# One-core conditional residual kernel: the order of the set-up work, and where small transfers, spare products and bias additions stand

### Which function is being tuned?

```python
# x (16,512,512), cond (16,256); K = 30
U = (cond @ W_dec + b_dec).reshape(B, 513, 30)          # W_dec (256, 513*30)
param = einsum('bik,kj->bij', U, V)                      # V (30, 512)
x = x + einsum('bsd,bde->bse', x, param[:, :-1]) + param[:, -1:]
styles = cond @ (affine_w / 16).T + affine_b             # (16, 512)
d = rsqrt(sum((weight[None] * styles[:, None])**2, axis=2) + 1e-8)
y = einsum('blc,oc->blo', x * styles[:, None], weight) * d[:, None]
x = x + clip(y + bias, -256, 256)
```

### What does the change do?

It does the following, all in or around the set-up:

- `v_mat` is loaded behind chunk 0 and `b_dec` and the last columns of W_dec behind chunk 7, on SP's queue, instead of at the start on ScalarE's (ACT's).
- The style products stand ahead of the transposes of W.
- 13 products of the identity with itself, whose results nobody reads, stand where PE waits.
- Tile 0 of batch 0 stands ahead of chunk 0, and the further tiles ahead of later chunks; tile 0 goes to another PSUM bank, so that `xt_ps` can still hold x; tile 3 of batch 1 stands behind chunk 7 with the turns inside it.
- x of batch 1 is loaded ahead of chunk 4 rather than chunk 5.
- The product for U's last row (16 columns) stands behind tile 3 of batch 1, and `product_h(2)` ahead of `product_h(1)`.
- ACT copies the `va` rows out of PSUM and POOL scales them by d (before, VectorE (DVE) did both in one operation); POOL also scales the eighth early tile, and its eight late bias additions are spread over eight steps of the loop. The `va_stat` subtractions on DVE come behind `make_x1(2, 1)`.

```diff
 # SP
             for q in range(CHUNKS):
-                if q == 5:
+                if q == 4:
                     eng.dma_start(x_in[1][:, :, :], x_v[1]).then_inc(x_loaded[1], 16)
                 load_dec(q)
+                if q == 0:
+                    eng.wait_ge(zeroed, 2)
+                    for g in range(4):
+                        eng.dma_start(v_raw[g * GR:g * GR + K, :], v_mat).then_inc(v_loaded, 16)
...
+            eng.dma_start(bdec_col[:, :, :], ...).then_inc(bdec_loaded, 16)
+            eng.dma_start(dec_last[:, :, :], ...).then_inc(last_loaded, 16)
 # PE
+            def keep_busy(bank, products):
+                for n in range(products):
+                    eng.matmul(bank[:, 0:P], ident[:, :], ident[:, :], start=True, stop=True)
+            keep_busy(xt_ps[:, CT - 1, :], 4)
             eng.wait_ge(affine_loaded, 16)
...
+            keep_busy(xt_ps[:, CT - 1, :], 2)
+            eng.wait_ge(setup_act, 3)
+            (the style products, from behind W)
+            keep_busy(xt_ps[:, CT - 1, :], 1)
             eng.wait_ge(weight_loaded, 16)
...
+            keep_busy(y_ps[0], 6)
...
 # transpose_x, batch 0: bank c waits for the square of W's tile c
+                    if b == 0:
+                        eng.wait_ge(setup_act, 8 + c)
...
 # the order on PE, before
-  transpose_x(0) make_u(0) [squares] [last row] make_u(1) first_tile(0) make_u(2) [V]
-  first_tile(1) make_u(3) first_tile(2) make_u(4) first_tile(3) [va] transpose_x(1)
-  make_u(5) second_tile(0) make_u(6) second_tile(1) make_u(7) second_tile(2, turns)
-  transpose_x(2) product_h(0) product_h(1) product_h(2) second_tile(3) add_rank(2)
 # and after
+  transpose_x(0) first_tile(0) make_u(0) [squares] first_tile(1) make_u(1) [V] first_tile(2)
+  make_u(2) first_tile(3) make_u(3) transpose_x(1) [va] second_tile(0) make_u(4)
+  second_tile(1) make_u(5) second_tile(2) make_u(6) make_u(7) second_tile(3, turns)
+  [last row] transpose_x(2) product_h(0) product_h(2) product_h(1) add_rank(2)
 # ACT, batch 0: the split of x first, the copies between
-            keep_xt(0)
-            for c in range(CT):
-                split_early_x(0, c)
+            split_early_x(0, 0)
+            for c in range(1, CT):
+                split_early_x(0, c)
+                keep_xt(0, range(c - 1, c))
+            keep_xt(0, range(CT - 1, CT))
 # POOL
+            eng.tensor_tensor(va_rows[0], va_rows[0], d_all[0][:, :], ALU.mult).then_inc(va_scaled, 1)
...
-            for b, t in LATE:
-                eng.tensor_tensor(late_y[b][t], late_y[b][t], bias_all[:, :], ALU.add)...
+                late_bias(b - EARLY)      # one at the end of each loop step
```

More of the change, by code:

```diff
@@ L181, in build @@
         second_y_kept = sem("second_y_kept")
-        second_y_scaled = sem("second_y_scaled")
+        late_h_done = sem("late_h_done")
+        va_scaled = sem("va_scaled")
         late_y_scaled = sem("late_y_scaled")
@@ L195, in build, with first_bank @@
         late_stored = sem("late_stored")
+        def first_bank(t):
+            return y_ps[1][:, :] if t == 0 else xt_ps[:, t, :]
         block = ctx.enter_context(nc.Block())
@@ L240, in _ @@
                         eng.dma_start(d_dram[:, g * P:(g + 1) * P], d_rows[g * BG:g * BG + B, :]).then_inc(d_stored, 16)
+            eng.dma_start(bdec_col[:, :, :], b_dec[0:C * K].rearrange("(t p k) -> p t k", p=P, k=K))\
+                .then_inc(bdec_loaded, 16)
+            eng.dma_start(dec_last[:, :, :], dec_v[:, :, C * K:(C + 1) * K]).then_inc(last_loaded, 16)
             eng.wait_ge(d_stored, 16 * 4)
@@ L244, in _ @@
                 eng.dma_start(d_all[b][:, :], d_dram[b].partition_broadcast(P)).then_inc(d_loaded[b], 16)
+            eng.wait_ge(setup_pe, 4 + CT)
+            eng.dma_start(x_in[0][:, :, :], x_v[2]).then_inc(x_loaded[0], 16)
             eng.dma_start(bias_all[:, :], bias.partition_broadcast(P)).then_inc(bias_loaded, 16)
-            eng.wait_ge(setup_pe, 3 + CT)
-            eng.dma_start(x_in[0][:, :, :], x_v[2]).then_inc(x_loaded[0], 16)
             eng.wait_ge(xt_done, CT * EARLY)
@@ L258, in _ @@
             eng.wait_ge(late_y_scaled, NT)
-            eng.wait_ge(setup_dve, 16)
+            eng.wait_ge(va_scaled, 1)
             eng.dma_start(d_all[0][:, :], d_dram[2].partition_broadcast(P)).then_inc(d_loaded[0], 16)
@@ L270, in _ @@
                             .then_inc(late_stacked[b], 16)
-            eng.wait_ge(late_y_scaled, 2 * NT - 1)
-            eng.wait_ge(second_y_scaled, 1)
-            eng.wait_ge(setup_dve, 17)
+            eng.wait_ge(late_y_scaled, 2 * NT)
+            eng.wait_ge(va_scaled, 2)
             eng.dma_start(d_all[1][:, :], d_dram[3].partition_broadcast(P)).then_inc(d_loaded[1], 16)
@@ L320, in _ @@
             eng.dma_start(affb_rows[:, :], affine_b.rearrange("(t p) -> t p", p=P)).then_inc(affb_loaded, 16)
-            eng.dma_start(dec_last[:, :, :], dec_v[:, :, C * K:(C + 1) * K]).then_inc(last_loaded, 16)
             eng.wait_ge(zeroed, 1)
@@ L333, in _ @@
                 .then_inc(setup_act, 1)
[L334 to L337, removed]
             for m in range(MT):
@@ L344, in _ @@
             for c in range(CT):
-                eng.wait_ge(setup_pe, 4 + c)
+                eng.wait_ge(setup_pe, 5 + c)
                 eng.activation(w_hi[:, c, :], xt_ps[:, c, :], ACT.Identity).then_inc(setup_act, 1)
             for c in range(CT):
-                eng.wait_ge(setup_dve, 1 + c)
+                eng.wait_ge(setup_dve, 3 + c)
                 eng.activation(w_sq[:, c, :], xt_ps[:, c, :], ACT.Square).then_inc(setup_act, 1)
@@ L354, in keep_xt @@
                     eng.wait_ge(xt_done, CT * b + c + 1)
+                    if b == 0:
+                        eng.wait_ge(xm_lo_done, c + 1)
                     eng.activation(xt_at(b, c), xt_ps[:, c, :], ACT.Identity).then_inc(xt_kept, 1)
@@ L358, in stack_h @@
                 n = b - EARLY
-                eng.wait_ge(h_done, b + 1)
+                eng.wait_ge(h_done, n + 1)
                 for g in range(4):
@@ L391, in keep_first_y @@
                 eng.wait_ge(y_done, t + 1)
-                eng.activation(y[:, t, :], xt_ps[:, t, :], ACT.Identity).then_inc(first_y_kept, 1)
+                eng.activation(y[:, t, :], first_bank(t), ACT.Identity).then_inc(first_y_kept, 1)
             def keep_second_y(t):
@@ L398, in keep_second_y @@
                 eng.activation(late_y[1][t], xt_ps[:, t, :], ACT.Identity).then_inc(second_y_kept, 1)
-            keep_xt(0)
-            eng.wait_ge(setup_dve, 5)
-            for c in range(CT):
+            eng.wait_ge(setup_dve, 1)
+            split_early_x(0, 0)
+            for c in range(1, CT):
                 split_early_x(0, c)
+                keep_xt(0, range(c - 1, c))
+            keep_xt(0, range(CT - 1, CT))
+            keep_first_y(0)
+            keep_rows(0)
             eng.wait_ge(setup_dve, 7)
             eng.activation(inv[:, :], var[:, :], ACT.Sqrt).then_inc(setup_act, 1)
-            keep_rows(0)
+            keep_first_y(1)
+            keep_rows(1)
             eng.wait_ge(v_loaded, 16 * 4)
             eng.activation(v_stat[:, :], v_raw[:, :], ACT.Identity).then_inc(setup_act, 1)
-            keep_rows(1)
-            keep_first_y(0)
-            eng.wait_ge(setup_pe, 11)
+            eng.wait_ge(setup_pe, 10)
             for c in range(CT):
@@ L420, in _ @@
             last.then_inc(setup_act, 1)
+            keep_first_y(2)
             keep_rows(2)
-            keep_first_y(1)
+            keep_first_y(3)
             keep_rows(3)
-            keep_first_y(2)
-            keep_rows(4)
-            keep_first_y(3)
             for c in range(CT):
@@ L429, in _ @@
                 split_early_x(1, c)
+            eng.wait_ge(setup_pe, 11)
+            eng.activation(va_rows[0][0:RANKS, :], h_ps[0:RANKS, :], ACT.Identity)
+            eng.activation(va_rows[1][GR:2 * GR, :], h_ps[RANKS:P, :], ACT.Identity).then_inc(setup_act, 1)
+            keep_rows(4)
             keep_rows(5)
             keep_second_y(0)
+            keep_second_y(1)
             keep_rows(6)
-            keep_second_y(1)
+            keep_second_y(2)
             keep_rows(7)
-            eng.wait_ge(setup_dve, 16)
+            keep_second_y(3)
+            keep_xt(2)
+            stack_h(2)
+            eng.wait_ge(late_h_done, EARLY)
+            for b in range(EARLY):
+                eng.activation(late_hi[b][:, :], r_ps[:, b * P:(b + 1) * P], ACT.Identity,
+                               bias=tab_all[:, b, U0:U0 + 1]).then_inc(late_hi_done, 1)
+            split_x1(2)
+            eng.wait_ge(va_scaled, 1)
             eng.activation(va_stat[0][0:RANKS, :], va_rows[0][0:RANKS, :], ACT.Identity).then_inc(setup_act, 1)
-            eng.wait_ge(setup_dve, 17)
+            eng.wait_ge(va_scaled, 2)
             for g in range(3):
@@ L441, in _ @@
             last.then_inc(setup_act, 1)
[L442 to L449, removed]
             def step(b, last=False):
```

(150 more changed lines are left out.)

3 lines of the change are left out of this document (removed).

### Where does the old version spend its time?

One profiled execution on the slowest core, in us unless ns is written; L12 is line 12 of the kernel. 1 busy time (PEld: TensorE's weight loads), 2 busy tenths in 40 slices (PEclk: granted clock), 3 DMA queues, 4 the chain that ended last, 5 costly groups with the idle time before them and its releaser, 6 DMA issues.

```text
span 310.9 us, 4981 instructions
## 1 busy us (share of the span) xinstructions
PE 294.6 (95%) x1931; PEld 228.2 (73%) x1931; DVE 213.0 (69%) x361; ACT 124.4 (40%) x243; POOL 167.7 (54%) x141
## 2 busy tenths in 40 slices
PE   3699999999999999999999999999999999999991
PEld 2675456597778787878887787878787778878881
DVE  0325202077768697988787878889796958686796
ACT  3565416256352433343535344252424243535300
POOL 4000000379655656675848576666758585747540
PEclk9999999999999999999999999999999999999997
DMA  6999999991152715334351917061433744433033
GB/s 159 340 381 390 385 401 384 395 365 42 28 122 95 270 36 173 133 130 149 111 187 43 375 58 272 34 235 71 156 148 138 284 148 171 158 138 152 2 157 114
DMA packets 19660, 58.52 MB, mean 188 GB/s; under 512 B 2536, under 2 KB 11836, under 8 KB 15668
## 3 DMA queue, kind: packets, MB, share of 16 engines
q1 hardware_dynamic: 18640, 57.86, 52.0%
q10 hardware_dynamic: 996, 0.34, 0.7%
HBM read 40.99 MB, written 16.81 MB: 186 GB/s over the span
## 4 chain that ended last, share of the span: by engine, by line
PE 75%; DMA 10%; DVE 8%; issue 2%; POOL 2%; SPq 1%; ACT 0%; DVEq 0%; POOLq 0%
PE y_ps L884 14%; PE y_ps L886 13%; PE y_ps L885 13%; PE xt_ps L808 9%; DMA dec<-in_L_cond_W_dec_dram 5%; PE h_ps L827 4%; PE y_ps L768 3%; PE xt_ps L836 3%; DMA x_in<-in_L_cond_weight_dram 3%; DMA x_in<-in_x_dram 3%; DVE xm_lo L493 2%; PE r_ps L849 2%; PE h_ps L849 2%; DVE y L520 2%; PE xt_ps L884 1%
## 5 line engine op out<-in xcount | busy, mean ns | idle before, releaser
L708 POOL TENSOR_TENSOR x<-x,y 128x512 f32<-128x512 f32 x52 | 67.7, 1305 | 53.5 <-DVE y L526 53.5
L884 PE MATMUL y_ps<-w_hi,xm_hi 128*128 128x512 f32 x224 | 91.3, 408 | 0.4 <-DVE xm_lo L493 0.4
L886 PE MATMUL y_ps<-w_hi,xm_lo 128*128 128x512 f32 x224 | 88.5, 395 | 0.0
L885 PE MATMUL y_ps<-w_lo,xm_hi 128*128 128x512 f32 x224 | 88.4, 395 | 0.0
L701 POOL TENSOR_TENSOR y<-y,bias_all 128x512 f32<-128x512 f32 x52 | 68.1, 1314 | 20.5 <-DVE y L520 20.5
L526 DVE TENSOR_SCALAR y<-y 128x512 f32<-128x512 f32 x52 | 43.1, 835 | 28.1 <-POOL y L701 28.0
L355 ACT ACTIVATE xt<-xt_ps 128x512 f32<-128x512 f32 x60 | 31.7, 604 | 73.1 <-PE xt_ps L808 73.1
L493 DVE SCALAR_TENSOR_TENSOR xm_lo<-xt_ps,tab_all,xm_hi 128x512 fp32r<-128x512 f32 x64 | 43.8, 744 | 20.4 <-ACT xm_hi L372 19.1
L884 PEld LDWEIGHTS y_ps<-w_hi,xm_hi 128*128 128x128 f32 x224 | 42.1, 188 | 12.4 <-issue 2.8
L886 PEld LDWEIGHTS y_ps<-w_hi,xm_lo 128*128 128x128 f32 x224 | 42.0, 188 | 10.3
L885 PEld LDWEIGHTS y_ps<-w_lo,xm_hi 128*128 128x128 f32 x224 | 42.2, 189 | 8.9
(11 more groups left out here) (131 smaller groups left out, 306.1 us busy)
## 6 DMA issues: line engine op xcount, KB each, us to landing
x_in<-in_x_dram SPq DMA_DIRECT2D x15, 1024.0 KB, 7.3
dec<-in_L_cond_W_dec_dram SPq DMA_DIRECT2D x14, 1020.0 KB, 14.8
out_dram<-x SPq DMA_DIRECT2D x13, 1024.0 KB, 4.8
d_all<-d_dram SPq DMA_DIRECT2D x16, 256.0 KB, 3.2
dec<-in_L_cond_W_dec_dram SPq DMA_DIRECT2D x2, 540.0 KB, 12.5
x_in<-in_L_cond_weight_dram SPq DMA_DIRECT2D x1, 1024.0 KB, 8.8
x<-in_x_dram SPq DMA_DIRECT2D x1, 1024.0 KB, 12.2
dec<-in_x_dram SPq DMA_DIRECT2D x1, 1024.0 KB, 6.5
```

The costliest lines, as they stand in the source:

```text
L708: eng.tensor_tensor(x1[half][:, t, :], x1[half][:, t, :], y[:, t, :], ALU.add).then_inc(out_ready, 1)
L884: eng.matmul(bank, xm_hi[half][:, c, toks], w_hi[:, c, :], start=c == 0, stop=False)
L885: eng.matmul(bank, xm_hi[half][:, c, toks], w_lo[:, c, :], start=False, stop=False)
L886: last = eng.matmul(bank, xm_lo[half][:, c, toks], w_hi[:, c, :], start=False, stop=c == CT - 1)
```

### What were the times without the change?

| what | value |
|---|---|
| time, median of 3 | 312.39 us (311.68 to 313.2) |
| the profiled execution | 312.65 us, span 310.9 us |
| PE busy | 294.6 us, 95% of the span |
| DVE, ACT, POOL busy | 213.0, 124.4, 167.7 us |
| granted clock of PE, mean | 0.993 |
| HBM over the span | 40.99 MB read, 16.81 MB written |
| chain that ended last | PE 75%, DMA 10%, DVE 8% |

### What was predicted before the run?

The prediction took PE to bound the whole kernel. It summed 312.4 - 4 (gain) + 2.2 (given back), stated as 310.2 us, and took 310.0 us, range 307.7 to 312.3 us.

### What happened to the run time?

Change in run time: +2.9%.

| | before | changed |
|---|---|---|
| time, median | 312.65 us (6 runs, 311.68 to 313.65) | 322.14 us (6 runs, 320.71 to 322.9) |
| ratio, 95% interval | | 1.0293 [1.0259, 1.0327] |
| span of the profiled execution | 310.9 us | 319.0 us |

The change makes the kernel 9.5 us slower. The page of the changed kernel: busy times, 40 slices of 8.0 us (PEclk is PE's granted clock in tenths of the full one), and the chain that ended last.

The account below looks back on a forecast made before the run.

Parts of the forecast that it names:

- the loop behind the set-up is hardly touched: Loop after the set-up: hardly changed, so the change is worth what it moves the start of add_rank(2), at about 76 us.
- some tenths in the first steps: First loop steps: later va_stat subtractions on DVE and bias additions on POOL may cost some tenths of a us.
- The slow case that the prediction named: Loop: chunk 4 frees its buffer late, chunk 7 arrives 3 us late, POOL delays y; 314 us (slower: chance 0.09).
- POOL's extra 1.3 us in a step: Loop step: POOL's added 1.3 us delays y, counted together with a late chunk 7 for a time of 314 us.
- The style products moved into the wait for W: Set-up: style products, 3.43 us behind W, fill PE's idle 2.77 us ahead of W.
- x of batch 0: Set-up: its transposes begin about as early or 1 to 2 us earlier; full PE rate saves 1.7 us on x.
- tile 0 waited 1.1 us for its split x (about 1 forecast): Set-up, batch 0: tile 0 follows its transposes at once and waits about 1 us for ACT and DVE to split x.
- 1.42 us showed ahead of `add_rank(2)` (1.2 forecast): End of set-up: product_h(1) alone precedes add_rank(2) while ACT stacks for 1.52 + 0.63 us; about 1.2 us shows.
- 4 less 2.2: Set-up: about 4 us gained (x 1.7, chunk 0 1.1, chunk waits at most 0.8), 2.2 us given back.
- W's transposes did not start 1.5 to 2 us later: Set-up: with the style products ahead of them, W's transposes were to start perhaps 1.5 to 2 us later than before.

### Why was the prediction wrong?

**The main cause.** The 9.5 us by which the changed kernel is slower (322.14 against 312.65 us) come from POOL's eight late bias additions being moved from a block ahead of the loop to the end of eight loop steps. The kernel before with this move alone took 321.61 us (1.029 [1.0262, 1.0318] of before, where the whole change has 1.0293); the changed kernel with only this move undone took 311.68 us (0.998 [0.9951, 1.0009]). The rest of the change gains perhaps 1 us, which is within the noise. In the loop, the addition of 1.46 us stands on POOL ahead of `add_bias` for tile 0 of the next batch. DVE waits for that `add_bias` to clip, and its program has `late_add_y` (which adds the low-rank part to an early tile) only behind the clip; for `late_add_y` PE waits with `late_rank_x`, the next small product of that tile (1.15 us in one such step). In this way the kernel lost 8.4 us in six steps (18.15 us a step instead of 16.74).

**Which step failed.** The prediction said that the loop behind the set-up is hardly touched, and gave the bias additions and the DVE subtractions together "some tenths in the first steps", which its sum then left out. With the additions back in their block and the subtractions left where the change has them the loss was gone, so the term that failed is that of the additions: about nothing forecast, 8.9 to 10.5 us measured. The prediction looked at the amount of work on POOL, which has room (busy 54% of the span), and not at what stands behind the addition in POOL's order. That the place decides and not the amount is shown by the changed kernel with the same additions in POOL's idle stretch of 2.8 us: 311.74 us, with more POOL work in the same 98 us (72.5 against 69.6 us busy) and no wait of PE there.

**Why it was paid in each step.** From 134 to 205 us the traces of both kernels show DVE waiting for POOL and POOL for DVE, and neither for PE. The two form a loop that takes 16.9 us in a step with an early tile (`late_add_y` of the kernel before at 153.37 and 170.28 us), while PE needed 16.5 us a step as long as nothing held it. So already before the change what was left between the end of `late_add_y` and `late_rank_x` shrank from step to step:

| kernel before, step of batch | 4 | 5 | 6 | 7 | 8 |
|---|---|---|---|---|---|
| `late_add_y` ends | 120.23 | 137.11 | 154.05 | 170.96 | 187.85 |
| PE takes up `late_rank_x` | 121.57 | 138.06 | 154.55 | 171.04 | 187.91 |
| left | 1.34 | 0.95 | 0.50 | 0.08 | 0.06 |

The addition makes this loop 1.2 us longer, and not 1.46, because the `add_bias` behind it took 1.28 us instead of 1.46. On POOL it is 3.92 us from the start of `late_finish` to that of the `finish` behind the next `add_bias` (151.01 to 154.93 us), where it was 2.69 us (149.18 to 151.87); `late_add_y` then came every 18.14 us (156.43, 174.57). The first two of the eight additions used up what PE had left, and the other six made it wait. In the idle stretch POOL waits for DVE anyway, so the loop kept its 16.91 us (151.41, 168.32) with the addition there.

**The slow case that the prediction named** joined a late chunk 7 of W_dec with "POOL's extra 1.3 us in a step" and came to 314 us. The chunk did not come late: PE waited for no chunk of W_dec. The 1.3 us was the right term, but it was counted as if it were paid about once, not in each step.

**What was right in the set-up, and what was not.** The style products moved into the wait for W (2.01 us there instead of 3.43 behind W), x of batch 0 was transposed in 2.04 us instead of 3.65, tile 0 waited 1.1 us for its split x (about 1 forecast), and 1.42 us showed ahead of `add_rank(2)` (1.2 forecast). That started at 72.56 instead of 75.83 us, a gain of 3.3 us; the terms of the forecast net 1.8 us (4 less 2.2). The sum has a slip: 312.4 - 4 + 2.2 is 310.6, not the 310.2 us that it was given as, and 310.0 was taken from there; the range given holds all three. W's transposes did not start 1.5 to 2 us later, as was forecast, but at 10.45 us against 10.52, so x of batch 0 began 2.3 us earlier.

**Where that gain went.** About 1.2 us went to the clock: behind `add_rank(2)` the granted clock was 0.50 (1.2 GHz) from 76 to 78 us, and a 512-column matmul took 0.63 us instead of 0.40.

```profile
76.00:78.00 2.00, 2.00 (x6) 1.54 (x5) 1.97 (x4) 1.92 (x4) 0.00 (x0) 0.50 0.10 25
```

(The clock is the third number from the end.) Another 1.2 us went into a wait that the prediction did not have: x of batch 4 is loaded by SP behind 24 small transfers, which it issues one after the other, and that load left at 89.90 us, 0.8 us later than before, although PE came earlier. The load is gated by SP, not by PE. With the bias additions in the idle stretch and this load put between the two groups of small transfers, the kernel took 309.76 us (0.992 [0.9885, 0.9954] of before); without the earlier load 311.74 us. That 309.76 us lies near the forecast of 310.0 us is no merit of the forecast, as it needs two edits that the change does not have. Without its bias move the change took 311.68 us, inside the range given, 307.7 to 312.3 us, but with about 1 us of gain, not clear of noise, less than the 1.8 us that the terms of the forecast come to.

### What carries over to other kernels?

An instruction moved on an engine that is half idle costs by what stands behind it in that engine's order: follow the first instruction behind the new place across the other engines to the critical one, and compare its slack with the inserted length. Read that slack in several steps: 0.5 us in one step was on its way from 1.3 us to nothing. Where two engines wait only for each other, as POOL and DVE here, they are a loop with a period of its own; when this period is as long as that of the critical engine, an insertion outside its idle stretch is paid in each step, so multiply by the steps. A gain ahead of a loop lasts only until the first wait on an engine that was not sped up; look for that wait, here the load issued by SP, before booking the gain.

### What did the runs show of the hardware?

PE's change to its full rate came at different times in executions of the same set-up code. With the late bias in the idle stretch the sixteen transposes of W took 1.91 us:

```profile
10.17 1.91 PE L809 MATMUL xt_ps<-ident,x_in 128*128 128x128 f32 x16
```

With only x of batch 4 loaded earlier besides, which changes nothing there, they took 3.62 us, and x of batch 0 started at 16.92 instead of 13.51 us:

```profile
12.03 3.62 PE L813 MATMUL xt_ps<-ident,x_in 128*128 128x128 f32 x16
```

The Trainium skill, TensorE: Matmul & The Clock Gate, section "What you observe", says that in matmuls issued back to back the moment of this change varies by 500 ns either way from run to run. Here, with waits between the products, it varied by more: the style products, which start at about 8 us in both, took 2.07 us in the one and 3.60 us in the other, and W's transposes were still slow from 12.03 us on.

The granted clock in the profile reads 1.00 from 2 to 22 us in the kernel before, although the sixteen transposes of x of batch 0 took 3.65 us there and those of batch 1 1.91 us. For the first microseconds these traces tell the rate by the durations only.

A clip on DVE (128 x 512, one input) took 0.43 us alone (before the change, at 157.64 us), and 1.50 us when a POOL operation on SBUF started just ahead of it: before the change at 151.94 us, POOL's `finish` having started at 151.87 us for 1.29 us. The Trainium skill, SBUF — State Buffer, section "Who interferes with whom", says that a DVE instruction in a mode with two ports is blocked until the POOL one is done; the end 0.28 us behind POOL's agrees with it.

24 transfers of 16 KB issued one behind the other kept SP's queue for 15.7 us, about 0.65 us each, from 73.57 to 89.23 us in the changed kernel; the DMA engines moved 17 and 28 GB/s in the two slices of the page from 72 to 88 us. So the issuing and not the bytes held up the load behind them. Issued between the two groups of twelve instead, the same load ended PE's wait of 1.5 us for it.
